# Cross-attention and a ternary FFN on one core: W_fc fetched ahead of the last two pairs' weights, another order of the first pairs and of the end

**Profiler page.** The page is one execution under the profiler, slowest core; times in us unless marked ns, Lnnn a source line. Parts: engine busy times, 40 slices in busy tenths (PEclk is TensorE's granted clock), DMA queues, the critical chain, the costliest instruction groups (busy, mean ns, idle before and its releaser), DMA issues.

```text
span 342.0 us, 8028 instructions
## 1 busy us (share of the span) xinstructions
PE 322.7 (94%) x2610; PEld 313.6 (92%) x2610; DVE 268.2 (78%) x567; ACT 267.5 (78%) x1053; POOL 209.3 (61%) x303
## 2 busy tenths in 40 slices
PE   7789799799999999999999999999999999897994
PEld 6778699699999999999999999999999998795984
DVE  2557488677798987888898788888987877677973
ACT  3778687588888888888888888888888888576760
POOL 3775759655886666766656856666668552209651
PEclk9999999899999999999999999999999999999999
DMA  6961014400000000000000000000000000000003
GB/s 207 367 204 52 3 47 125 169 2 0 3 0 3 3 0 2 1 3 3 1 2 2 1 2 0 4 2 0 3 3 0 3 1 2 0 2 0 3 19 104
DMA packets 10392, 11.51 MB, mean 34 GB/s; under 512 B 752, under 2 KB 9968, under 8 KB 10224
## 3 DMA queue, kind: packets, MB, share of 16 engines
q1 hardware_dynamic: 10064, 11.01, 9.8%
q10 hardware_dynamic: 288, 0.00, 0.0%
HBM read 9.96 MB, written 1.05 MB: 32 GB/s over the span
## 4 chain that ended last, share of the span: by engine, by line
PE 77%; DVE 6%; issue 5%; POOL 5%; ACT 4%; DMA 2%; SPq 0%; POOLq 0%; DVEq 0%; ACTq 0%
PE bT L764 7%; PE bO L674 4%; PE bO L676 4%; PE bO L675 4%; PE bY L674 4%; PE bA L674 4%; PE bA L676 4%; PE bA L675 4%; PE bY L676 4%; PE bS L674 4%; PE bY L675 4%; PE bT L732 4%; PE bS L675 4%; PE bS L676 4%; PE bT L741 4%
## 5 line engine op out<-in xcount | busy, mean ns | idle before, releaser
L405 POOL TENSOR_SCALAR Pr<-Pr,rs 128x256 f32<-128x256 f32 x128 | 65.4, 523 | 58.9 <-DVE rs L1071 53.1
L538 ACT ACTIVATE Pr<-bS,nb 128x256 f32<-128x256 f32 x128 | 59.2, 472 | 0.0
L400 POOL TENSOR_TENSOR rr<-sse,mhalf 128x8 f32<-128x8 f32 x31 | 51.7, 1666 | 2.6
L1064 DVE TENSOR_REDUCE nb<-bS 128x2 f32<-128x512 f32 x64 | 44.1, 689 | 7.4 <-PE bS L676 3.8
L546 ACT ACTIVATE PTh<-bT 128x512 fp32r<-128x512 f32 x64 | 39.2, 615 | 13.1 <-PE bT L764 13.1
L1025 DVE TENSOR_TENSOR PTl<-bT,PTh 128x512 fp32r<-128x512 f32 x64 | 43.5, 680 | 3.4 <-ACT PTh L546 3.3
L552 ACT ACTIVATE Oh<-bO 128x256 fp32r<-128x256 f32 x64 | 25.4, 397 | 23.1 <-PE bO L676 22.9
L674 PE MATMUL bO<-PTh,ch 128*128 128x256 f32 x128 | 39.3, 307 | 3.5 <-DVE PTl L1025 2.4
L674 PE MATMUL bY<-WWh,Oh 128*128 128x256 f32 x128 | 41.3, 323 | 1.3 <-DVE WWl L1025 1.3
L1025 DVE TENSOR_TENSOR Ol<-bO,Oh 128x256 fp32r<-128x256 f32 x64 | 26.8, 419 | 18.1 <-ACT Oh L552 18.0
L764 PE MATMUL bT<-ident,Pr 128*128 128x128 f32 x256 | 38.4, 272 | 0.0
(11 more groups left out here) (202 smaller groups left out, 1137.1 us busy)
## 6 DMA issues: line engine op xcount, KB each, us to landing
Wqr<-in_L_xattn_Wq SPq DMA_DIRECT2D x8, 256.0 KB, 4.3
Wor<-in_L_xattn_Wo SPq DMA_DIRECT2D x2, 1024.0 KB, 9.8
Wkr<-in_L_xattn_Wk SPq DMA_DIRECT2D x8, 128.0 KB, 2.9
Wvr<-in_L_xattn_Wv SPq DMA_DIRECT2D x1, 1024.0 KB, 7.8
WvT<-in_L_ffn_W_fc SPq DMA_DIRECT2D x1, 1024.0 KB, 6.4
Wor<-in_L_ffn_W_proj SPq DMA_DIRECT2D x1, 1024.0 KB, 8.1
out<-xn SPq DMA_DIRECT2D x4, 256.0 KB, 2.1
xt<-in_x SPq DMA_DIRECT2D x1, 768.0 KB, 10.9
```

The lines of the kernel that those rows point to most:

```text
L400: gp.tensor_tensor(rr[:, :], sse[:, :], mhalf[:, 0:2 * UT], ALU.pow).then_inc(r_done, 1)
L405: last = gp.tensor_scalar(Pr[u][:, t, :], Pr[u][:, t, :], rs[u][:, t:t + 1], 1.0, ALU.mult, ALU.mult)
L538: last = act.activation(Pr[u][:, t, :], bS[u][:, t * SKV:(t + 1) * SKV], ACT.Exp, bias=nb[u][:, t:t + 1], scale=1.0, accum_out=su[u][:, t: ...
L1064: dve.tensor_reduce(nb[u][:, :], bS[u][:, :].rearrange("p (t k) -> p t k", t=QT), AX.X, ALU.max, negate=True).then_inc(nb_done[u], 1)
```

**Starting point.**

- time, median of 3 runs: 344.18 us (343.06 to 346.47)
- profiled execution: 344.1 us, its span 342.0 us
- mean granted TensorE clock: 0.993
- busy: PE, DVE, ACT, POOL: 94%, 78%, 78%, 61%

**Task.**

```
def xattn(h, e):                     # h = layernorm(x), e = ctx
    q = rmsnorm((h @ Wq) per head) * gq
    k = rmsnorm((e @ Wk) per head) * gk
    v = (e @ Wv) per head
    attn = softmax(q k^T / sqrt(128))
    return concat(attn v) @ Wo
def ffn(h):
    u = square(relu(h @ ternary(W_fc)^T))        # 1024 wide
    return (u * rsqrt(mean(u*u) + eps)) @ ternary(W_proj)^T
x = x + xattn(layernorm(x), ctx)
x = x + ffn(layernorm(x))
```

**Patch.** W_fc's DMA and its wait move from behind all pairs' weights to behind pair 5's. Wv is loaded in two halves, the first ahead of pair 1's weights. The warm-up is 15 transposes, the turn of the first context tiles and 6 more. Pair 1's norms are taken in two parts ahead of POOL's loop, the queries' first; the loop's own norms start with pair 2. Two Wv turns go before `turn_k(0)`. Product 2 goes into bT[1], right after products 0 and 1, and the others move up by one place; `turn_k(1)` waits for its difference. On ACT `ctx_copy(0)` goes behind `square_k(0)` and the Wv copies are spread; on DVE the cast of pair 1's Wq goes behind `k_norm(0)` and `q_norm(0)` before `k_lo(0)`. At the end `up(0)` goes behind `attend(30, 0)`, `ln_rstd(8, 3)` behind the third sum on POOL, and the last `sums_f` before `down(14)`.

```diff
-        WARM = 26
+        WARM = [15, 6]
-        ww_banks = [bO, bY, bO, bY, bO, bY, bY, bY]
-        WW_FREE = [0, 0, 1, 2, 3, 4, 6, 7]
+        ww_banks = [bO, bY, bT[1], bO, bY, bO, bY, bY]
+        WW_FREE = [0, 0, 0, 1, 2, 4, 5, 7]
...
# SP
             sp.dma_start(ct[:, KT:NT, :], ctx_v[:, KT:NT, :]).then_inc(s_c[1], 16)
+            load_wv(0)
             load_k(1)
             load_q(1)
-            sp.dma_start(Wvr[:, :, :], Wv.rearrange("p (h d) -> p h d", d=D)).then_inc(s_wv, 16)
+            load_wv(1)
             load_wo(0)
...
             for n in range(4, PAIRS):
                 load_k(n)
                 load_q(n)
-            sp.wait_ge(ww_done, PAIRS)
-            sp.dma_start(fpr[0].rearrange(flat3).rearrange("p (j d) -> p j d", j=HT),
-                         W_fc.rearrange("(j p) d -> p j d", p=P)).then_inc(s_ffn[0], 16)
+                if n == 5:
+                    sp.wait_ge(ww_done, PAIRS)
+                    sp.dma_start(fpr[0].rearrange(flat3).rearrange("p (j d) -> p j d", j=HT),
+                                 W_fc.rearrange("(j p) d -> p j d", p=P)).then_inc(s_ffn[0], 16)
...
# POOL
+            def query_norms(n):
+                gp.wait_ge(sqq_done, n + 1)
+                gp.tensor_scalar(sse[:, 0:UT], ss[:, 0:UT], EPS * D, None, ALU.add).then_inc(sse_done, 1)
+                gp.wait_ge(sse_done, n + 1)
+                if n >= 1:
+                    gp.wait_ge(qn_done, n)
+                gp.tensor_tensor(rr[:, 0:UT], sse[:, 0:UT], mhalf[:, 0:UT], ALU.pow).then_inc(r_done, 1)
...
             split_q_hi(2)
             split_q_lo(2)
+            query_norms(1)
+            key_norms(1)
             for i in range(-1, STEPS):
-                if pair(i + 2):
+                if pair(i + 2) and i >= 0:
                     norms(i + 2)
...
-            ln_rstd(2 * B, B - 1)
...
+                if m == 2:
+                    ln_rstd(2 * B, B - 1)
...
# ACT
-            ctx_copy(0)
             x_hi(1)
             act.wait_ge(s_table, 1)
             square_k(0)
+            ctx_copy(0)
             ctx_hi(1, bS[1][:, :])
             ctx_hi(2, bS[0][:, KT * P:2 * KT * P])
             square_q(0)
+            wv_copy(0)
             act.wait_ge(s_gg, 1)
             k_hi(0)
-            for n in range(H // 4):
-                wv_copy(n)
+            wv_copy(1)
+            wv_copy(2)
+            wv_copy(3)
...
# PE
             def turn_k(n):
                 pe.wait_ge(kn_done, n + 1)
+                if n == 1:
+                    pe.wait_ge(wwl_done, 3)
...
             queries(0)
+            pe.wait_ge(s_wv[0], 16)
+            turn_wv(0)
+            turn_wv(1)
             turn_k(0)
...
                 if i == -1:
                     wv_wo(0)
                     wv_wo(1)
+                    wv_wo(2)
...
                     turn_w(3)
-                    up(0)
                 if pair(i):
                     attend(i, 0)
+                if i == STEPS - 2:
+                    up(0)
...
             for m in range(2 * HT):
-                if m == 2 * HT - 1:
-                    sums_f(1, h4[(2 * HT - 2) % 3], False, False)
-                    pe.wait_ge(h4_done, 2 * HT)
-                    sums_f(1, h4[(2 * HT - 1) % 3], False, True)
                 down(m)
...
                     sums_f(1, ha[:, 1, :], True, False)
+                    pe.wait_ge(h4_done, 2 * HT - 1)
+                    sums_f(1, h4[(2 * HT - 2) % 3], False, False)
+                    pe.wait_ge(h4_done, 2 * HT)
+                    sums_f(1, h4[(2 * HT - 1) % 3], False, True)
...
# DVE
             x_lo(1)
+            ctx_lo(1, bS[1][:, :])
+            ctx_lo(2, bS[0][:, KT * P:2 * KT * P])
+            k_norm(0)
             dve.wait_ge(s_wq[1], 16)
             dve.tensor_copy(Wqh[1], Wqr[1][:, :, :]).then_inc(wqh1_done, 1)
             dve.wait_ge(wqh1_done, 1)
             dve.tensor_tensor(Wql[1], Wqr[1][:, :, :], Wqh[1].bitcast(f32), ALU.subtract).then_inc(wql1_done, 1)
-            ctx_lo(1, bS[1][:, :])
-            ctx_lo(2, bS[0][:, KT * P:2 * KT * P])
-            k_norm(0)
+            q_norm(0)
             k_lo(0)
-            q_norm(0)
             q_lo(0)
```

More of the change, by code:

```diff
@@ L234, in xattn_ffn @@
         wql1_done = sem("wql1_done")
-        ssek0_done = sem("ssek0_done")
-        rk0_done = sem("rk0_done")
+        ssek_done = sem("ssek_done")
+        rk_done = sem("rk_done")
         f1_done = sem("f1_done")
@@ L314, in load_q, with load_wv @@
                              Wq.rearrange("(c p) n -> p c n", p=P)[:, :, p:p + 2 * D]).then_inc(s_wq[n % 2], 16)
+            def load_wv(m):
+                hs_ = slice(m * H // 2, (m + 1) * H // 2)
+                sp.dma_start(Wvr[:, hs_, :], Wv.rearrange("p (h d) -> p h d", d=D)[:, hs_, :]).then_inc(s_wv[m], 16)
             def load_wo(m):
@@ L422, in ternary, with key_norms @@
                                  gsr[p][:, :].unsqueeze(2).broadcast_to([P, CG, GROUP]), ALU.mult).then_inc(t_done, 1)
+            def key_norms(n):
+                gp.wait_ge(sqk_done, n + 1)
+                gp.tensor_scalar(sse[:, UT:2 * UT], ss[:, UT:2 * UT], EPS * D, None, ALU.add).then_inc(ssek_done, 1)
+                gp.wait_ge(ssek_done, n + 1)
+                if n >= 1:
+                    gp.wait_ge(kn_done, n)
+                gp.tensor_tensor(rr[:, UT:2 * UT], sse[:, UT:2 * UT], mhalf[:, 0:UT], ALU.pow).then_inc(rk_done, 1)
+            def query_norms(n):
+                gp.wait_ge(sqq_done, n + 1)
+                gp.tensor_scalar(sse[:, 0:UT], ss[:, 0:UT], EPS * D, None, ALU.add).then_inc(sse_done, 1)
+                gp.wait_ge(sse_done, n + 1)
+                if n >= 1:
+                    gp.wait_ge(qn_done, n)
+                gp.tensor_tensor(rr[:, 0:UT], sse[:, 0:UT], mhalf[:, 0:UT], ALU.pow).then_inc(r_done, 1)
             split_k_hi(0)
@@ L428, in _ @@
             split_q_lo(0)
[L429 to L436, removed]
+            key_norms(0)
+            query_norms(0)
             split_k_hi(1)
@@ L506, in square_k @@
                 act.wait_ge(k_done, n + 1)
+                if n == 2:
+                    act.wait_ge(ssek_done, n)
                 if n >= 1:
@@ L620, in _ @@
                 if i == 0:
-                    ww_hi(2)
                     ww_hi(3)
-                if i == 1:
-                    ww_hi(7)
+                    ww_hi(4)
                 if pair(i):
@@ L627, in _ @@
                 if i == 0:
-                    ww_hi(4)
+                    ww_hi(5)
                 if i == STEPS - 2:
@@ L635, in _ @@
                 if i == 0:
-                    ww_hi(5)
+                    ww_hi(6)
                 if pair(i):
@@ L643, in _ @@
                     ww_hi(1)
+                    ww_hi(2)
                 if pair(i + 2):
@@ L650, in _ @@
                 if i == 0:
-                    ww_hi(6)
+                    ww_hi(7)
                 if pair(i + 3):
@@ L869, in _ @@
             pe.wait_ge(s_const, 3)
-            for _ in range(WARM):
+            for n in range(sum(WARM)):
+                if n == WARM[0]:
+                    pe.wait_ge(s_c[0], 16)
+                    turn_ctx(0, bS[0][:, 0:KT * P])
                 pe.transpose(bA[:, 0:P], ident[:, :], ident[:, :])
-            pe.wait_ge(s_c[0], 16)
-            turn_ctx(0, bS[0][:, 0:KT * P])
             turn_x(1)
@@ L879, in _ @@
             queries(0)
+            pe.wait_ge(s_wv[0], 16)
+            turn_wv(0)
+            turn_wv(1)
             turn_k(0)
-            pe.wait_ge(s_wv, 16)
-            for n in range(H // 4):
-                turn_wv(n)
+            pe.wait_ge(s_wv[1], 16)
+            turn_wv(2)
+            turn_wv(3)
             turn_q(0)
@@ L900, in _ @@
                 if i == 0:
-                    wv_wo(4)
+                    wv_wo(5)
                 if pair(i):
@@ L934, in _ @@
                 if i == 0:
-                    wv_wo(6)
+                    wv_wo(7)
                 if pair(i + 2):
@@ L1044, in k_norm @@
             def k_norm(n):
-                if n == 0:
-                    dve.wait_ge(rk0_done, 1)
-                else:
+                if n < 2:
+                    dve.wait_ge(rk_done, n + 1)
+                if n >= 1:
                     dve.wait_ge(kt_done, n)
@@ L1197, in _ @@
                     ww_lo(1)
+                    ww_lo(2)
                 if pair(i + 2):
```

22 lines of the change are left out of this document (9 added, 13 removed).

**Outcome.** New time over old: 0.9692, so faster.

The kernel after takes **334.03 us** (median of 6 runs, 333.03 to 335.39), the kernel before in the same comparison 344.35 us (343.06 to 346.47): ratio 0.9692 with a 95% interval of 0.9648 to 0.9737. The profiled execution took 334.17 us, its span is 332.4 us. The forecast of 333.2 us was 0.8 us too low, inside its range.

What follows compares the result with a forecast made beforehand. TensorE, busy nine tenths or more in nearly every slice, was taken as the bound. Terms 4.2 + 4.2 + 1.0 + 0.6 + 0.9 = 10.9 us off 344.1 gave 333.2 us, range 330.5 to 337.5.

Steps and rivals of the forecast that it cites:

- W_fc: Pair at 56.75 us: fetching W_fc ahead of pairs 6 and 7 cuts 12.40 to 8.20, 4.2 us, bounds 2.4 to 4.2.
- the rival of a late W_fc: W_fc's wait for the products holds it, so it does not come early: 337.4 us, chance 0.03.
- The head: First turn of keys to pair 1's second attend: reordering starts that attend at 44.3, not 48.55; 4.2 us, bounds 1.4 to 5.6.
- What is given back: New head waits: turn_k(1) for product 2's difference 0.3 us, product 5 for product 3's 0.45, scores(2) for keys' low part 1.0.
- up(0): Behind attend(30, 0), up(0) fills TensorE's 1.02 us wait at 293.78: 1.0 us, bounds 0 to 1.0.
- The root behind the third sum: Last batch's ln_rstd behind POOL's third sum removes waits up to TensorE's 1.53 us at 310.59: 0.6 us, bounds 0.2 to 1.5.
- The price of the two normalisations beside POOL's sums: Last batch: each VectorE normalisation stands behind one POOL sum, giving 0.6 us; without contention 1.5, as a rival 332.3, chance 0.15.
- The last sums: Kernel's end: 16 small matmuls ahead of down(14) ready the rms about 1.1 us earlier; 0.9 us, bounds 0 to 1.1.

Runs made afterwards that it cites:

- a_again: The kernel after, unchanged, timed and traced once more: 333.89 us, ratio 0.9676 to the kernel before.
- a_rstd_old: The kernel after with POOL's reciprocal root of the last batch's normalisation ahead of its four sums again, as in the kernel before: 334.31 us.
- a_sums8: The kernel after without the last 16 one-column matmuls of the final sums, so 8 instead of 24: 332.6 us, ratio 0.9642 to the kernel before.
- a_cast_early: The kernel after with VectorE's cast and difference of the second Wq pair ahead of two context differences and the key norm: 333.56 us, ratio 0.967.
- b_sums24: The kernel before with only the last sums moved ahead of the last product but one, 24 one-column sums in a row: 345.01 us, ratio 0.9997.

**Why the prediction was right, and the step that failed.**

- **W_fc**, 4.2: 4.20 by the traces, 4.6 by the kernel with that edit alone. Issue (35.52) and landing (41.0) were as laid out, so the rival of a late W_fc is out, and so is the low clock behind the stall.
- **The head**, 4.2: 3.62, and not by chance of one execution. The three traces with the old head have the first scores of pair 2 at 41.95 to 42.53, the eight with the new one (after, a_again and six others) at 38.05 to 39.24: 3.6 between the means. What is given back was smaller than forecast (none at turn_k(1) for 0.3, 0.23 at product 5 for 0.45, 0.67 ahead of scores(2) for 1.0), but turn_q(0) came at 15.22 and not at 14.25. Of these 0.97 the query norm's power has 0.40: it was put at 1.05 from a row beside which VectorE subtracted from PSUM, and took 1.45 beside a difference of two SBUF tiles. The other 0.57 is its start: 0.79 lie between its end and turn_q(0), so 14.25 needs a start at 12.41, and it was 12.98. The first key product was 0.39 earlier than before (7.83), as forecast, the first query product 0.15 (9.65), since the turn of the context between them waited for its load. This was put at nothing: the load stands just ahead of the half of Wv that was moved up, and was 6.3 us on its way instead of 5.5.

```profile
ct<-in_ctx SPq DMA_DIRECT2D x1, 384.0 KB, 5.5
...
ct<-in_ctx SPq DMA_DIRECT2D x1, 384.0 KB, 6.3
```

Over the traces this flight is 4.9 to 5.5 with the old head and 5.0 to 6.3 with the new one, and turn_q(0) follows it: 14.21 at 5.0 (a_rstd_old, whose scores(2) at 38.05 lie next to the 37.9 of the forecast), 14.91 to 15.11 at 5.8 to 6.1, 15.22 and 15.29 at 6.3. In the last of these (a_sums8) the power took 1.04, but the addition ahead of it, which now had the difference beside it, 0.76 instead of 0.23. That the half of Wv is what lengthens the flight is argued and not shown, since no run moves it alone; nor was any other part of the head's order undone by itself.
- **up(0)**, 1.0: 0.90 between the traces, 0.95 when undone.
- **The root behind the third sum**, 0.6: 1.04 between the traces, 0.96 when undone. The price of the two normalisations beside POOL's sums was put at 0.9 (1.5 less 0.6); taking it away gives 0.66. Both went slow, 1.26 each beside the sums and 0.36 each without them. The Trainium skill, SBUF — State Buffer, "Who interferes with whom", says that VectorE in a two-port mode and GpSimd lock each other out of a shared port pair for a whole instruction; these two rows agree. The wait that this leaves at turn_x(8) and down(4) was named; only its size was too high.
- **The last sums**, 0.9: **this step failed**, with 0.17 lost in the profiled execution. That down(15) would end last was right; that it would end at about 336.8 of the old time base took the high clock for granted. With the clock at 1.00 throughout (a_cast_early) the end takes 5.44 us, a gain of 1.03 on the 6.47 of before. With it at 0.50 behind the sums it takes up to 6.64 (6.72 in b_sums24). The seven traces with this order on the kernel after have 5.44 to 6.64, 5.97 in the mean, so the step is worth about 0.5 by the traces; the times show none of it. In the old order the end is 6.46 to 6.48 in three traces whatever the clock, since POOL's power covers it.

The misses (-0.6, -0.1, +0.4 and -1.1) turn the 10.9 into 9.6 in the spans; the medians differ by 10.3. That the forecast came within 0.8 us owes a little to the +0.4 and to the 0.3 won outside the spans, which no term had.

Four readings of the prediction were wrong and moved nothing. One slice in the middle of the earlier trace rows is thin, not two. Five transposes at the fast rate of the earlier trace rows are 0.36 us, not 0.6. The clock's column in the earlier trace rows is 1.00 in both half us, so that it "comes up at about 6.0" is read from the starts alone. And 13.4 off 344.1 is 330.7, not 330.5.

What is left open is when the clock falls. Of eight traces with 24 one-column matmuls in a row it fell in seven before the last product ended, of five with 8 and 16 apart in two, and not in the one with 8. Of the 36 timed executions of the kernel after and its variants with 24 in a row, 7 have a mean clock of 0.997 or more, of the six with 8 all. So the number matters, but it doesn't decide alone: three of those 7 are among the four of a_cast_early, the same program fell at different moments, and what else decides it was not found. The Trainium skill, TensorE: Matmul & The Clock Gate, Part 1, ties the clock to how busy TensorE is and names idle stretches as what lowers it; here the records have it busy for 1.00 of each us in which the clock fell.

**What to carry to other kernels.**

A weight that is fetched last though it is needed in the middle is worth finding first: one moved DMA gave 4.2 of the 9.6 us. When a load is moved up, look also at the flights of the loads that were issued just ahead of it. When a wait of TensorE is filled with matmuls of one column, look at the granted clock behind them before the gain is counted, and at who ended last before, since a slower engine may have covered the low clock. A duration taken from a row holds only with the same neighbour on the other engine; moving the neighbour away from one instruction may put it beside the next.

**What the runs showed of the hardware.**

- 16 or 24 matmuls with 128 rows and one column, in a row and with TensorE busy throughout, were followed by a granted clock of 0.50 before the last product ended in nine of thirteen traces; in the one with 8 it stayed at 1.00, and the six timed executions of that kernel had a mean of 0.997 to 1.000.
- POOL's power on 128x4 takes 1.04 us alone and 1.43 to 1.45 when VectorE's difference of two 128x512 tiles in SBUF runs beside it from its start (1.17 where the difference began 0.3 us later); VectorE's difference takes 1.21 instead of 0.69 when it runs beside POOL's subtractions; two normalisations of 128x256 take 2.52 instead of 0.72 beside POOL's sums.
- With the same code ahead of them, the first scores of pair 2 vary by 1.2 us between executions (38.05 to 39.24), and the flight of a load of 384 KB in the first us by 1.3 (5.0 to 6.3); the wait of the context's turn for that load, 0.22 in after and 0.57 in the latest of them, is a part of it.
